# Gated cross-attention with a mixture of experts: attention groups reordered and double-banked

**Profile.** How to read it: one execution, slowest core, us unless ns; L and a number is a source line. 1 busy time by engine, 2 the same in 40 slices (tenths; PEclk the granted TensorE clock), 3 DMA queues, 4 the chain that set the end, 5 groups by cost and what they waited for, 6 DMA issues and landing times.

```text
span 305.6 us, 8524 instructions
## 1 busy us (share of the span) xinstructions
PE 268.5 (88%) x3147; PEld 237.0 (78%) x3147; DVE 205.5 (67%) x525; ACT 152.1 (50%) x275; POOL 179.7 (59%) x172
## 2 busy tenths in 40 slices
PE   6789866963799999999999999999999999999800
PEld 2768754632399989999999999999999999999700
DVE  2675999689689979789697964664655646556200
ACT  1557873987256747475656724334244343342200
POOL 4450663126574886878777877566576575666320
PEclk9999999579899999999999999999999999999975
DMA  7999999854106878778778788787887887876227
GB/s 224 368 371 385 373 388 387 315 206 191 54 24 199 272 209 270 241 220 266 224 238 258 199 259 251 225 271 207 249 256 209 255 238 222 271 207 187 34 30 275
DMA packets 31975, 72.76 MB, mean 238 GB/s; under 512 B 4407, under 2 KB 18269, under 8 KB 31421
## 3 DMA queue, kind: packets, MB, share of 16 engines
q10 hardware_dynamic: 11261, 40.43, 34.1%
q0 software_dynamic: 8512, 9.99, 20.0%
q1 hardware_dynamic: 12160, 21.76, 20.0%
HBM read 27.06 MB, written 11.55 MB: 126 GB/s over the span
## 4 chain that ended last, share of the span: by engine, by line
PE 65%; DVE 17%; DMA 5%; POOL 3%; issue 3%; ACT 1%; ACTq 1%; POOLq 0%; DVEq 0%
PE ps L1087 9%; PE ps L1088 9%; PE ps L1089 9%; PE ps L1106 9%; PE ps L1104 9%; PE ps L1105 9%; PE ps L1068 3%; DMA arena<-u_rows,arena 2%; DVE stats L659 2%; DVE w L653 2%; DVE xs L706 2%; DVE arena L801 2%; DMA w<-in_L_ffn_router_w 2%; POOL z_rows L415 1%; PE ps L954 1%
## 5 line engine op out<-in xcount | busy, mean ns | idle before, releaser
L1089 PE MATMUL ps<-arena,xs 128*128 128x128 f16 x544 | 92.9, 219 | 0.0
L1087 PE MATMUL ps<-arena,xs 128*128 128x128 f16 x544 | 92.9, 219 | 0.0
L1088 PE MATMUL ps<-arena,xs 128*128 128x128 f16 x544 | 92.9, 219 | 0.0
L610 ACT ACTIVATE ps<-ps 128x512 f32<-128x512 f32 x74 | 43.0, 581 | 92.8 <-PE ps L1089 91.7
L415 POOL DMA_INDIRECT z_rows<-arena x37 | 60.5, 1636 | 43.9 <-DVE arena L854 29.3
L1104 PE MATMUL ps<-w,arena 128*128 x296 | 80.7, 273 | 0.9 <-DVE arena L854 0.8
L861 DVE SCALAR_TENSOR_TENSOR arena<-ps,arena 128x512 f16<-128x512 f32 x74 | 47.6, 684 | 49.8 <-ACT arena L616 49.8
L1105 PE MATMUL ps<-w,arena 128*128 x296 | 80.7, 273 | 0.0
L1106 PE MATMUL ps<-w,arena 128*128 x296 | 80.7, 273 | 0.0
L397 POOL DMA_INDIRECT slot_w<-w_rows,arena x37 | 48.6, 1315 | 11.4 <-issue 11.4
L1088 PEld LDWEIGHTS ps<-arena,xs 128*128 128x128 f16 x544 | 53.2, 98 | 0.4
(11 more groups left out here) (176 smaller groups left out, 337.2 us busy)
## 6 DMA issues: line engine op xcount, KB each, us to landing
xs<-w ACTq DMA_DIRECT2D x68, 512.0 KB
w<-in_L_ffn_W SPq DMA_DIRECT2D x16, 1024.0 KB, 13.8
xs<-in_x SPq DMA_DIRECT2D x4, 512.0 KB, 8.1
u_rows<-arena ACTq DMA_DIRECT2D x4, 512.0 KB, 6.4
z_rows<-xs ACTq DMA_DIRECT2D x2, 1024.0 KB, 4.3
out<-z_rows SPq DMA_DIRECT2D x1, 2048.0 KB, 8.0
arena<-u_rows,arena POOLq DMA_INDIRECT x39, 4.0
slot_w<-w_rows,arena POOLq DMA_INDIRECT x37
```

The lines of the kernel that those rows point to most:

```text
L610: act.activation(ps[:, 2 + half], ps[:, half], ACT.Silu, scale=1.0 / (W_SCALE * X_SCALE)).then_inc(silu_done, 1)
L1087: pe.matmul(o, hi[:, part], xh[:, s, k], start=(k == 0), stop=False)
L1088: pe.matmul(o, hi[:, part], xl[:, s, k], start=False, stop=False)
L1089: ins = pe.matmul(o, lo[:, part], xh[:, s, k], start=False, stop=(k == KD - 1))
```

**Starting point.**

| what | value |
|---|---|
| median of three runs | 308.99 us (308.2, 308.99, 319.3) |
| the profiled execution | 307.3 us, span 305.6 us |
| PE busy | 268.5 us (88%) |
| DVE busy | 205.5 us (67%) |
| POOL busy | 179.7 us (59%) |
| ACT busy | 152.1 us (50%) |
| chain that ended last | PE 65%, DVE 17%, DMA 5%, POOL 3%, issue 3% |

**Task.**

```python
x = x + tanh(g_xattn) * attention(layernorm(x), ctx, ctx, Wq, bq, Wk, bk, Wv, bv)   # softmax(q k / 16) v
xn = layernorm(x) * gamma + beta
probs = softmax(xn @ router_w.T / 1.5)                   # 8 experts
weights, chosen = top_k(probs, 2)                        # two choices per row
y = sum over the choices of weights * (silu(xn @ W1[chosen]) @ W2[chosen])   # 256 -> 1024 -> 256
out = x + tanh(g_ffn) * (y + layernorm(x))               # the residual is the normalized x
```

**Patch.** There are two banks for scores (2 and 6, by the group's parity) and second copies of the denominators, the gate factors and the logits. TensorE makes scores of group t+1 ahead of the attention product of group t, and turns the rows of group t+2 behind it; VectorE runs `centre(t+1)` ahead of `attend(t)`; ScalarE runs the exponentials of t+1 and `norm_x(t+2)` in step t. The values, their transposes and their product with the router are made per batch instead of both at once. The statistics of the fourth group's first norm are taken ahead of the loop, and GpSimd makes the powers for groups 2 and 3 ahead of the first `power_x2`. `choose(2)` stands ahead of `attend(3)`. VectorE's third weight split moves from the attention part to the first expert tile, and the fourth to sixth each one tile later; ScalarE's fifth moves out of the routing part. `WARM[1]` goes from 6 to 2.

```diff
--- before.py
+++ after.py
@@ -43,11 +43,11 @@
-FILL = [[0], [1], [2], [], []]
-FILL_UPPER = [[0], [1], [2], [], [3]]
-ROUTING_UPPER = [4]
-LATE_LOWER = [[3], [4], [5], [6], [7], [], [8], [9], [], [10], [11], [], [12], [13], [], [14], [15]]
-LATE_UPPER = [[n for n in ns if n not in ROUTING_UPPER + FILL_UPPER[NG]] for ns in LATE_LOWER]
+FILL = [[], [1], [], [], []]
+FILL_UPPER = [[1], [2], [], [3], []]
+ROUTING_UPPER = []
+LATE_LOWER = [[2], [3], [4], [5], [6], [7], [8], [9], [], [10], [11], [], [12], [13], [], [14], [15]]
+LATE_UPPER = [[n for n in ns if n not in ROUTING_UPPER + sum(FILL_UPPER, [])] for ns in LATE_LOWER]
@@ -55,7 +55,7 @@
-WARM = [12, 6, 8, 12, 4]
+WARM = [12, 2, 8, 12, 4]
@@ -166,8 +166,13 @@
         vr = sb("vr", [P, B, E])
         vT = setup[:, 1536:1536 + KD * B * C].rearrange("p (k b c) -> p k b c", k=KD, b=B)
         sd1 = sb("sd1", [P, 2, G])
-        den = sb("den", [P, G])
-        lg_x = sb("lg_x", [P, 2, G, E])
+        den = sb("den", [P, 2, G])
+        gate = sb("gate", [P, 2, G])
+
+        def score_bank(g):
+            return ps[:, 2 + 4 * (g % 2), 0:G * CX].rearrange("p (i c) -> p i c", i=G)
+
+        lg_x = sb("lg_x", [P, 3, G, E])
         gb16 = sb("gb16", [P, KD, 2])
         stats = sb("stats", [P, G, 6])
         mv = sb("mv", [P, 2, 2, G, 2])
@@ -180,7 +185,7 @@
         res_scale = sb("res_scale", [P, 3, NG, G])
         x_bias = sb("x_bias", [P, 2, G])
         small = sb("small", [P, 4, G])
-        lg = sb("lg", [P, G, E])
+        lg = sb("lg", [P, 2, G, E])
         top = sb("top", [P, NT, E])
         top_no = sb("top_no", [P, NT, E], mybir.dt.uint32)
         sel = sb("sel", [P, TOP, NT, E])
...
@@ -369,8 +374,9 @@
             numbers(expert_no[:], [[0, G], [1, E]], 0, 0)
             numbers(unused_row, [[0, -(-TILES // GAP)], [P, GAP]], UNUSED + NT, 1)
             for t in range(NG):
-                if t + 2 < NG:
-                    power_x(t + 2)
+                if t == 0:
+                    power_x(2)
+                    power_x(3)
                 power_x2(t)
@@ -492,7 +498,7 @@
             act.wait_ge(vectors_made, 1)
             copy(s_bias[0:1, :, 0:C], ps[0:1, 7, 32:32 + B * C].rearrange("p (b c) -> p b c", b=B))
             copy(r_bias[:], ps[:, 7, 200:208])
-            act.activation(gb16[:], cols[:, :, 2:4], ACT.Copy, scale=X_SCALE).then_inc(setup_copied, 1)
+            act.activation(gb16[:], cols[:, :, 2:4], ACT.Copy, scale=X_SCALE).then_inc(gb16_made, 1)
             def norm_x(g):
@@ -517,38 +523,48 @@
                 act.wait_ge(u_made, g + 1)
                 act.dma_start(u_view[:, G * g:G * g + G, :], ub[:, g % 2]).then_inc(u_written[g], 16)
-            for n in FILL_UPPER[0]:
-                upper(n)
+            def exponentials(g):
+                act.wait_ge(centred, g + 1)
+                for i in range(G):
+                    ins = act.activation(pr[:, g % 2, i], score_bank(g)[:, i, 0:C], ACT.Exp, scale=BETA,
+                                         bias=small[:, 0, i:i + 1], accum_out=den[:, g % 2, i:i + 1])
+                ins.then_inc(exped, 1)
+
+            upper(0)
+            exponentials(0)
+            turned_x(1)
+            act.wait_ge(setup_pe, 5)
+            copy(v_sb[0:C, 0:D], ps[0:C, 4, 0:D])
+            act.activation(tg[:], ps[:, 5, 400:402], ACT.Tanh).then_inc(gates_made, 1)
             for t in range(NG):
-                act.wait_ge(centred, t + 1)
-                for i in range(G):
-                    ins = act.activation(pr[:, t % 2, i], ps[:, 2, i * CX:i * CX + C], ACT.Exp, scale=BETA,
-                                         bias=small[:, 0, i:i + 1], accum_out=den[:, i:i + 1])
-                ins.then_inc(exped, 1)
-                if t == 0:
-                    act.wait_ge(setup_pe, 5)
-                    copy(v_sb[0:C], ps[0:C, 3])
-                    act.activation(tg[:], ps[:, 5, 400:402], ACT.Tanh).then_inc(gates_made, 1)
                 act.wait_ge(p_turned, t + 1)
                 act.activation(pT[0:C], ps[0:C, 3], ACT.Copy).then_inc(pT_made, 1)
-                if t + 1 < NG:
-                    turned_x(t + 1)
                 if t == 0:
                     act.wait_ge(setup_pe, 6)
-                    copy(vT, ps[:, 6, 0:KD * B * C].rearrange("p (k b c) -> p k b c", k=KD, b=B))
+                    copy(vT[:, :, 0], ps[:, 7, 0:KD * C].rearrange("p (k c) -> p k c", k=KD))
+                if t + 2 < NG:
+                    norm_x(t + 2)
+                if t + 1 < NG:
+                    exponentials(t + 1)
+                if t == 0:
                     act.wait_ge(setup_pe, 7)
-                    copy(vr[0:C], ps[0:C, 6, 320:320 + B * E].rearrange("p (b e) -> p b e", b=B))
+                    copy(vr[0:C, 0], ps[0:C, 7, 320:320 + E])
+                    act.wait_ge(setup_pe, 8)
+                    copy(v_sb[0:C, D:2 * D], ps[0:C, 3, 0:D])
+                if t + 2 < NG:
+                    turned_x(t + 2)
+                if t == 1:
+                    act.wait_ge(setup_pe, 9)
+                    copy(vT[:, :, 1], ps[:, 3, 0:KD * C].rearrange("p (k c) -> p k c", k=KD))
+                    act.wait_ge(setup_pe, 10)
+                    copy(vr[0:C, 1], ps[0:C, 3, 320:320 + E])
+                for n in FILL_UPPER[t][:1] if t == 3 else ():
+                    upper(n)
                 if t >= 1:
                     norm_u(t - 1)
-                    if t == 1:
-                        norm_x(3)
-                    for n in FILL_UPPER[t + 1][:1] if t >= 2 else ():
-                        upper(n)
                     store_u(t - 1)
-                for n in FILL_UPPER[t + 1][t >= 2:]:
+                for n in FILL_UPPER[t] if t < 3 else ():
                     upper(n)
-                if t == 0:
-                    norm_x(2)
             def residual(g):
                 act.wait_ge(res_coded, 2 * g + 2)
@@ -685,26 +701,26 @@
             def centre(g):
                 dve.wait_ge(scored, g + 1)
-                scores = ps[:, 2, 0:G * CX].rearrange("p (i c) -> p i c", i=G)
+                scores = score_bank(g)
                 if g >= 2:
                     spread_x(g)
                 link(dve.tensor_reduce(small[:, 1], scores[:, :, 0:C], AX.X, ALU.max))
-                link(dve.tensor_tensor(lg_x[:, g % 2], scores[:, :, C:CX], sd1[:, g % 2].unsqueeze(2).to_broadcast([P, G, E]),
+                link(dve.tensor_tensor(lg_x[:, g % 3], scores[:, :, C:CX], sd1[:, g % 2].unsqueeze(2).to_broadcast([P, G, E]),
                                        ALU.mult))
                 dve.tensor_scalar(small[:, 0], small[:, 1], -BETA, None, ALU.mult).then_inc(centred, 1)
             def attend(g):
                 dve.wait_ge(exped, g + 1)
-                link(dve.reciprocal(small[:, 2], den[:]))
+                link(dve.reciprocal(small[:, 2], den[:, g % 2]))
                 if g == 0:
                     dve.wait_ge(gates_made, 1)
-                link(dve.tensor_scalar(small[:, 3], small[:, 2], tg[:, 0:1], None, ALU.mult))
+                link(dve.tensor_scalar(gate[:, g % 2], small[:, 2], tg[:, 0:1], None, ALU.mult))
                 dve.wait_ge(attended, g + 1)
                 for i in range(G):
                     row = xs[:, G * g + i]
                     ins = dve.scalar_tensor_tensor(out=row, in0=ps[:, 4 + i // 2, D * (i % 2):D * (i % 2) + D],
-                                                   scalar=small[:, 3, i:i + 1], in1=row, op0=ALU.mult, op1=ALU.add)
+                                                   scalar=gate[:, g % 2, i:i + 1], in1=row, op0=ALU.mult, op1=ALU.add)
                 ins.then_inc(x2_made, 1)
                 dve.wait_ge(x2_made, g + 1)
                 moments(g, 1)
@@ -713,26 +729,26 @@
                 dve.tensor_scalar(var2[:, 0, g], var, 1.0 + EPS, EPS * EPS, ALU.mult, ALU.add)
                 dve.tensor_scalar(less_mean[:, g], mean, -1.0, None, ALU.mult)
                 dve.tensor_scalar(var2[:, 1, g], var, EPS, None, ALU.add).then_inc(stats2, 1)
+                dve.wait_ge(logits_done, g + 1)
+                dve.tensor_tensor(lg[:, g % 2], ps[:, 7, 400:400 + G * E].rearrange("p (i e) -> p i e", i=G),
+                                  gate[:, g % 2].unsqueeze(2).to_broadcast([P, G, E]), ALU.mult).then_inc(u_logits_read, 1)
             def logits(g):
-                dve.wait_ge(logits_done, g + 1)
-                dve.tensor_tensor(lg[:], ps[:, 6 + g % 2, 0:G * E].rearrange("p (i e) -> p i e", i=G),
-                                  small[:, 3].unsqueeze(2).to_broadcast([P, G, E]), ALU.mult).then_inc(u_logits_read, 1)
                 dve.wait_ge(u_logits_read, g + 1)
-                link(dve.tensor_tensor(lg[:], lg[:], lg_x[:, g % 2], ALU.add))
+                link(dve.tensor_tensor(lg[:, g % 2], lg[:, g % 2], lg_x[:, g % 3], ALU.add))
                 dve.wait_ge(pow2, g + 1)
-                link(dve.tensor_tensor(lg[:], lg[:], rstd2[:, 0, g].unsqueeze(2).to_broadcast([P, G, E]), ALU.mult))
```

(117 more changed lines are left out.)

**Forecast.** VectorE was taken to set the end from 26 to 64.3 us. Of 10.6 us removed, about 4.5 remain after new waits; less up to 0.5 for the moved split, net about 4 of 309: 304.8 us, between 300.5 and 308.8.

**Outcome.** New time over old: 0.9897, so faster.

The changed kernel takes 305.96 us (median of 20 executions) against 308.42 us for the kernel before (20 executions). The ratio is 0.9897, with a 95% interval of 0.9866 to 0.9928: a gain of about 3.2 us (0.0103 of 308.42), between 2.2 and 4.1 us.

The account below looks back on a forecast made before the run.

Parts of the forecast that it names:

- weight split: VectorE's attention part, 26 to 64.3 us: one weight split leaves this stretch for the first expert tiles, taking 2.19 us off.
- the statistics of the fourth group's first norm: VectorE's attention part: these statistics, about 2.0 us, move into the wait ahead of the first update.
- one centring: VectorE's attention part: one centring, 0.8 us, also moves into the wait ahead of the first update.
- new waits: VectorE would newly wait about 4 us in groups 1 and 2 and over 1 us behind the last update.
- the wait of 5.6 us ahead of the fourth update: From 50.79 to 56.38 us VectorE waits about 5.6 us for exponentials, their turn and the product; this wait goes.
- the first update would hardly move: Attention part: with scores (1.91 us) now ahead of TensorE's product, the first update still starts near 25.9 us.
- The split in the first expert tiles: First six expert tiles: VectorE has some room beside TensorE, so the moved split costs up to 0.5 us.
- the way to the other side: Fewer warming matmuls lower TensorE's clock from 0.91, TensorE and ScalarE set each group: 311 us; chance of slower 0.05.

**Why the prediction was right.**

The forecast was 304.8 us, a gain of about 4 us, within 300.5 to 308.8 us; measured were 305.96 us and a gain of 3.2 us (2.2 to 4.1). Point by point:

- **The cause: VectorE has 5.0 us less to do between the first update and the last choice, and the new order lets that pay.** An update adds a group's attention result to x; the last choice ends the attention part. Between the two, a weight split (2.2 us), the statistics of the fourth group's first norm (2.0 us), one centring (0.8 us) and a wait of 2.83 us are gone; new waits of 3.9 us stand against them. The forecast named these terms. They pay because the exponentials of a group, their turn and the product now run beside the update of the group ahead. With VectorE's order alone undone in the changed kernel, so that a group is centred behind the update ahead of it, VectorE waited 21.3 us for products and the kernel took 1.0436 of the time before instead of 0.9897. That kernel keeps TensorE's new order, so it shows that the rest gives no gain without VectorE's order, and not what the reorder is worth against the old one. The order also needs GpSimd's: with the power for the fourth group's first norm put back behind the powers of the first group's second norm, ScalarE waited 2.5 us for it and the ratio was 1.0059. Either part, undone alone, takes the whole gain.
- **The weight split: 2.2 us, but only in the new order.** The forecast counted the whole length of the split that moves to the first expert tile. With that move alone in the kernel before there was no gain (ratio 1.0133, interval 1.0015 to 1.0250): VectorE waited 2.08 us for the product in its place. With the split put back into the changed kernel, the profiled execution became 2.2 us longer from the first scores to the last choice, and nearly the whole gain was lost (0.9993 against 0.9897). A step on VectorE's chain is worth its length only if nothing else was about to hold VectorE at the next point.
- **Mis-sized: the wait of 5.6 us ahead of the fourth update.** The forecast took all the time from the start of the fourth group's exponentials to its update as a wait of VectorE that would go. The timeline of the kernel before has that wait at 2.83 us, since the second group's choice and the third group's logits ran in the first half. This wait did go. The chain of waits shows which engine the end hung on, not what the others did.
- **Mis-sized the other way: the new waits.** The forecast put over 5 us against the gain (4 us in the groups, over 1 us behind the last update). The trace of the changed kernel has 2.4 us ahead of the third group's centring, 0.4 us ahead of the second update, and 1.1 us behind the last update for GpSimd's power: 3.9 us. The last term was right; that the first update would hardly move was right too (10.97 us behind the first scores before, 10.76 us after).
- **So the sum held by luck in part: its errors cancelled.** The forecast's own terms do not give its figure: 10.6 us off the path less about 5 us of new waits leave some 5.5 us, and it went on with 4.5, so 1 us was taken off that no term names. The wait that went was put 2.8 us too high, the new waits some 1.2 us too high. By the traces it is 2.83 + 2.19 (split) + 2.0 (statistics) + 0.81 (one centring) - 3.9 = 3.9 us, and between the first update and the last choice they have 38.34 us before and 34.14 us after, 4.2 us less.
- **The split in the first expert tiles: no cost is seen.** The forecast had set aside 0.5 us; from the last choice to the last tile's output it is 222.5 us before and 222.4 us after. Other profiled kernels with the split there took 222.5 to 224.1 us, so a cost of 0.5 us is not excluded.
- **The warming matmuls, the way to the other side.** The forecast's danger was that two of them instead of six in each pass would let TensorE's clock fall and its series set each group. The clock did fall: granted 0.82 between 26 and 64.3 us, against 0.91 before. But with six of them in the changed kernel the clock between 26 and 60 us rose from 0.81 to 0.94 and the kernel was no faster: ratio 0.9952 (0.9909 to 0.9996) against 0.9897 (0.9866 to 0.9928), and the trace 1.1 us longer from the first scores to the last choice. They stand in TensorE's own series of each group.

Left open: what the third group's choice ahead of the last update is worth (put back behind it, the ratio was 0.9835 with an interval of 0.9711 to 0.9959, and the trace behind the third update was as long, 16.06 against 16.14 us); what the statistics, the second bank and the values per batch give each, as none of them was undone alone; and why the measured gain of 3.2 us is less than the 4.4 us that the traces show from the first scores on. The interval reaches 4.1 us, and TensorE's clock ahead of the first scores, which together with a late landing moved their start by up to 3.6 us from one profiled execution to another (shown below), may have been low more often with one kernel than with the other; no run settles that.

**What to carry to other kernels.**

When one engine's work for a group needs a round trip through two others, start the next group's round trip ahead of this group's long work, and then look for every small value that the earlier start needs earlier: here a power of 128 x 4 numbers that came too late on a third engine cost the whole gain (ratio 1.0059 against 0.9897). Read an engine's wait from its own timeline, and price the removal of a step by what that engine would wait for next, not by the step's length. After such a change ask again which engine is the bound, since a split that was free filling before was paid in full in the new order (2.2 us), and four more warming matmuls in each pass cost 1.1 us of the trace there.

**What the runs showed of the hardware.**

**TensorE's clock in the first microseconds differs from execution to execution.** The first matmuls after the warming ones wait for the router's rows. Two profiled executions, first the kernel before, then the changed one (timeline of TensorE; line 899 and 918, 914 and 933 are the same code):

```profile
8.11 0.26 PE L899 MATMUL ps<-ident,w 12*128 12x12 f32 x2 [0.92 <-DMA w<-in_L_ffn_router_w]
9.48 1.29 PE L914 MATMUL ps<-setup 128*128 128x154 f32 x8 [0.25 <-ACT setup L458]
```

```profile
8.64 0.26 PE L918 MATMUL ps<-ident,w 12*128 12x12 f32 x2 [1.81 <-DMA w<-in_L_ffn_router_w]
10.01 2.39 PE L933 MATMUL ps<-setup 128*128 128x154 f32 x8
```

With a wait of 0.92 us the clock stayed full, with 1.81 us it was granted at half from 10 to 16 us, and the scores started 3.6 us later, of which 0.5 us is the later landing. Both happen with either order: the kernel before with only the split moved had a wait of 1.93 us and a fall to half (granted 0.78 from 10 to 16 us), and the changed kernel with the split put back had 0.76 us and none. How often each happens, the traces do not show.

**Half the clock is nearly half the speed for the warming matmuls.** Two of them in the chain, first in the changed kernel (granted clock 1.00), then in the changed kernel with the centring behind the update (granted 0.50):

```profile
32.35 0.45 PE ps L909 x2
```

```profile
34.77 0.87 PE ps L909 x2
```

That is 0.225 and 0.435 us for one of 512 columns. The Trainium skill, "TensorE: Matmul & The Clock Gate", section "Wait — 56ns, not 53.3ns?", gives 215.7 ns and 426.7 ns between such matmuls at the two rates. The trace agrees to within 10 ns.

**A GpSimd instruction of 0.2 us can take as long as a weight split of VectorE.** VectorE's split and GpSimd's multiplication of 128 x 4 numbers beside it, in the changed kernel's timelines, with the next such instruction of GpSimd:

```profile
43.49 2.29 DVE L669 SCALAR_TENSOR_TENSOR w<-w 128x2048 f16<-128x2048 f32 x1
```

```profile
43.69 2.14 POOL L345 TENSOR_TENSOR res_scale<-rstd,tg 128x4 f32<-128x4 f32 x1
45.91 0.20 POOL L348 TENSOR_TENSOR res_scale<-res_scale,ones_f 128x4 f32<-128x4 f32 x1
```

It started 0.2 us behind the split and ended with it. The Trainium skill, "SBUF — State Buffer", section "SBUF: two separate sides", says that VectorE instructions with two operands in SBUF and GpSimd instructions that read SBUF take a common pair of ports in turn, each for a whole instruction. The trace agrees: 2.14 us beside the split, 0.20 us behind it. In the kernel before, such an instruction of GpSimd (line 335) took 2.10 us beside the split at 40.80 us; with that split moved alone it took 0.20 us. What the delay costs the kernel, no run shows.
